# Cross attention of a perceiver block: values held in the array, probabilities of two units streamed past them, softmax scale applied before the turn

## The chip, the cores and the metric

The kernel runs as one program on the 8 cores of one Trainium2 chip. Each core has a matrix engine (TensorE: PE for the multiplications, PEld for its weight loads), a vector engine (VectorE, DVE), a scalar engine (ScalarE, ACT), a general engine (GpSimd, POOL), and a queue that only issues transfers (SyncE, SP). Engines work through their own instruction lists and meet at semaphores. Matrix results go to PSUM, 8 banks of 512 float32 columns on 128 partitions; all else lies in SBUF.

The metric is the device time of the slowest core in microseconds. Before the change it is 512.95 us, the median of three runs (512.23 to 517.83).

## The reference, cut to what matters

Six sublayers are added to a residual `x` of 4 batches x 64 rows x 1024. The change lies in the fourth, the second cross attention: 32 query heads on 4 key/value heads of width 128, 1024 context rows and the 64 latent rows as keys, so 1088 keys.

```python
hidden_states = jnp.concatenate([context, latents], axis=1)
q = (latents @ Wq).reshape(b, q_len, N_KV_HEADS, N_GROUPS, HEAD_DIM)
k = (hidden_states @ Wk).reshape(b, kv_len, N_KV_HEADS, HEAD_DIM)
v = (hidden_states @ Wv).reshape(b, kv_len, N_KV_HEADS, HEAD_DIM)
scores = jnp.einsum('bqhgd,bkhd->bhgqk', q, k) * scale
attn = jax.nn.softmax(scores.astype(jnp.float32), axis=-1).astype(q.dtype)
out = jnp.einsum('bhgqk,bkhd->bqhgd', attn, v)
out = out.reshape(b, q_len, N_HEADS * HEAD_DIM)
return out @ Wo
```

After it come self attention (`k1`, `v1`, `q1`, `wd1` below) and a feed-forward with 4-bit weights.

## The kernel before, in words

Two cores share a batch. Both compute all of it up to the last product of the feed-forward, of which each has half the columns. Float32 weights stream from HBM through a ring of 9 slots of 1 MB (`slot`, `load`); SP issues load `g` when the slot's old chunk `g - 9` has been used (`w_used`, raised by `natural_chunk`, line 183). Loads are issued in the order of `STREAM`: `wox` (16 chunks, the output projection of the cross attention), then `k1`, `v1`, `q1`, `wd1` (40 chunks).

**Units.** The cross attention runs over 16 units of two query heads. Two heads x 64 rows fill 128 partitions. For a unit n:

- `scores(n)`: 6 products of 512 columns on PE (line 743) into banks 0, 1 or 2, 3. Queries, keys, values and probabilities are split into a high and a low bfloat16 part, and three of the four cross products are taken (`PAIRS`).
- `top(n)`, `negated(n)` on DVE (lines 1407, 1412): the row maximum.
- `exponent(n)` on ACT (lines 1122, 1124): exponentials of 1024 + 64 scores, with row sums in `esum`, raises `ex_done`.
- the turn on PE (line 811): the 128 x 1088 float32 probabilities are transposed in nine blocks, in the three groups q = 0, 1, 2 of 4, 4 and 1 blocks, into banks 5, 6, 7.
- ACT copies each group as bfloat16 into `pTx[0]` (line 1152), DVE puts what is left into `pTx[1]` (line 1433).
- the value product on PE (line 821): 27 products, probabilities stationary and 128 value columns moving, into `pv_block` of bank 7.
- DVE adds the two sums, takes the reciprocal (lines 1435, 1437) and scales the product by it into `orow` (line 1443).
- `turn_out` on PE (line 792) transposes `orow`, ACT copies it to `ox` (`out_columns`, line 1129).
- `output_chunk(c)` multiplies with chunk c of `wox` (line 183), two units late.

**The order** is written out by hand, one list for each engine. PE in unit n: turn of unit n, with `turn_out(n-1)` ahead of its last group; `scores(n+2)`; `output_chunk(n-2)`; value product of unit n. ACT: copies of unit n, `out_columns(n-1)` among them, then `exponent(n+1)`. DVE: low parts of unit n, sum and reciprocal, `top(n+2)`, `negated(n+2)`, scaling of the product.

Meanwhile POOL prepares tables of the feed-forward (lines 571 to 592: per piece a transfer of its own, four TENSOR_SCALAR and two TENSOR_TENSOR instructions on SBUF). They are needed (`s3_set`) at line 923, late in the self attention.

Of the kernel before, what the change touches and what calls it, by code (L numbers as in the profile page):

```python
# [28 lines left out]
P = 128  # L29
# [77 lines left out]
def build(nc, a, y_d):  # L107
    with ExitStack() as ctx:
# [227 lines left out]
        def kv_vector(n):  # L336
# [39 lines left out]
        qx = [c3(HX * S).rearrange("p (h t) -> p h t", h=HX) for _ in range(2)]  # L376
        qrow3 = [c3(HALF, F32) for _ in range(2)]
# [9 lines left out]
        pTx = [ca3(KTX * P).rearrange("p (t c) -> p t c", t=KTX) for _ in range(2)]  # L387
        orow = [ca3(P, F32) for _ in range(2)]
        ox = ca3(HX * S, F32).rearrange("p (h t) -> p h t", h=HX)
        END_C3 = c3.at * 2  # L390
        TURN_QX = (0, 1, 5, 1)
        mx, nmax, den, rden = (column(2) for _ in range(4))
# [4 lines left out]
         px_lo, pv_done, o_ready, ot_done, ox_done) = sems(  # L397
            "xl_done qrow_done trq_done qx_hi qx_lo latkv_done latv_hi latv_lo krow_ready trk_done latk_hi "
            "latk_lo lat_done lat_kept lat_max sx_done mx_step den_step nmax_ready ex_done px_done px_hi "
            "px_lo pv_done o_ready ot_done ox_done")  # L400
# [4 lines left out]
        pv_block, out_block = bank(7)[:, 256:384], bank(7)[:, 128:256]  # L405
# [189 lines left out]
        def _(_m):  # L595
# [192 lines left out]
            def turn_out(n):  # L788
                M.wait_ge(o_ready, n + 1)
                if n >= 1:  # L790
                    M.wait_ge(ox_done, n)
                M.transpose(out_block, orow[n % 2], ident[:]).then_inc(ot_done, 1)

            def output_chunk(c):
                landed(M, FIRST["wox"] + c)
                M.wait_ge(ox_done, c + 1)
# [6 lines left out]
            for n in range(UNITS):  # L803
                M.wait_ge(ex_done, n + 1)
                for q in range(3):
                    if q == 2 and n >= 1:
                        turn_out(n - 1)
                    for kk in range(1 if q == 2 else 4):
                        kt = 4 * q + kk
                        keys = slice(kt * P, min((kt + 1) * P, NKX))  # L810
                        ins = M.transpose(key_block(q)[:, kk * P:(kk + 1) * P], probx[n % 2][:, keys], ident[:])  # L811
                    ins.then_inc(px_done, 1)
                if n + 2 < UNITS:
                    scores(n + 2)
# [12 lines left out]
            output_chunk(UNITS - 1)  # L827


# [187 lines left out]
        def _(_a):  # L1017
# [109 lines left out]
            def out_columns(n):  # L1127
                A.wait_ge(ot_done, n + 1)
                A.copy(ox[:, 2 * n:2 * n + 2, :], out_block.rearrange("p (h t) -> p h t", h=2)).then_inc(ox_done, 1)
# [15 lines left out]
            for n in range(UNITS):  # L1145
                for q in range(3):
                    A.wait_ge(px_done, 3 * n + q + 1)
                    k = 1 if q == 2 else 4
                    rows = 64 if q == 2 else P
                    if q == 2 and n >= 1:  # L1150
                        out_columns(n - 1)
                    A.copy(pTx[0][0:rows, 4 * q:4 * q + k, :], key_block(q).rearrange("p (k c) -> p k c", k=k)  # L1152
                           ).then_inc(px_hi, 1)
                if n + 1 < UNITS:
                    exponent(n + 1)
            out_columns(UNITS - 1)


# [48 lines left out]
        def _(_v):  # L1207
# [218 lines left out]
            V.wait_ge(lat_max, 2)  # L1426
            for n in range(UNITS):
                s = n % 2
                for q in range(3):
# [3 lines left out]
                    V.tensor_tensor(pTx[1][0:rows, 4 * q:4 * q + k, :], key_block(q).rearrange("p (k c) -> p k c", k=k),  # L1433
                                    pTx[0][0:rows, 4 * q:4 * q + k, :], ALU.subtract).then_inc(px_lo, 1)
                V.tensor_tensor(den[:, s:s + 1], esum[:, s, 0:1], esum[:, s, 1:2], ALU.add).then_inc(den_step, 1)
                V.wait_ge(den_step, 2 * n + 1)
                V.reciprocal(rden[:, s:s + 1], den[:, s:s + 1]).then_inc(den_step, 1)
# [225 lines left out]
```

## Time and profile before

| | |
|---|---|
| median of three runs | 512.95 us |
| span of the profiled execution, slowest core (core 4) | 506.6 us |
| spans of the eight cores | 500.7 to 506.6 us |
| PE busy | 463.5 us (91%) |
| DVE, ACT, POOL busy | 280.8, 128.3, 125.0 us |
| chain that ended last | PE 70%, DMA 17%, DVE 9% |
| the 16 units on core 4 | from 196.4 us to 293.4 us |

No time is told of the profiled execution beside its span. So 512.95 - 506.6 = 6.35 us is taken as what lies around the span. All times below count from the span's start on core 4. A row of the chain of waits says when a piece began, how long it held the chain, on which engine and line. A row of the timeline says start, duration, engine, line, operation, output and inputs.

### The profile page before, as it was taken

To read this page: it belongs to the slowest core of one execution; us is meant where nothing else is said; L and a number is where in the kernel's file an instruction comes from. 1 tells how busy PE (TensorE), PEld (TensorE's weight loads), DVE (VectorE), ACT (ScalarE), POOL (GpSimd) and SP (SyncE) were. 2 spreads that over 40 slices of the span, in tenths; PEclk is the share of its full clock that TensorE was granted. 3 is DMA by queue.
4 is the path that set the end of the run, shared out by engine and by line. 5 is a ranking of instruction groups with operands and counts; after the bars stand their busy time and mean duration, and the time that the engine had idled before them with its cause. 6 is when DMAs were issued, how large, how long until landed. Compare 5 with 4: busy or idle time off the path is not lost.

```text
span 506.6 us, 7256 instructions; the slowest of 8 cores (500.7 to 506.6 us)
## 1 busy us (share of the span) xinstructions
PE 463.5 (91%) x2957; PEld 217.5 (43%) x2957; DVE 280.8 (55%) x516; ACT 128.3 (25%) x253; POOL 125.0 (25%) x162
## 2 busy tenths in 40 slices
PE   2598999999999999999999979998879889999997
PEld 1363746736444345555566523333322242222262
DVE  2578255486331436655555321047717988787756
ACT  3384123312021244644444401121110010010000
POOL 0000000000046988888888700000000000000000
PEclk9799999999999999999999979999999989999999
DMA  8999999065389999965555769999999700000000
GB/s 233 332 336 329 340 330 315 16 204 213 105 278 316 312 321 340 362 208 187 188 181 175 258 197 309 334 343 347 343 349 339 259 1 0 1 0 2 0 1 10
DMA packets 18035, 110.35 MB, mean 218 GB/s; under 512 B 3331, under 2 KB 3763, under 8 KB 5563
## 3 DMA queue, kind: packets, MB, share of 16 engines
q1 hardware_dynamic: 16819, 104.77, 60.9%
q0 software_dynamic: 1184, 5.13, 3.5%
q8 instruction: 23, 0.38, 0.3%
q14 instruction: 9, 0.07, 0.0%
HBM read 109.76 MB, written 0.13 MB: 217 GB/s over the span
## 4 chain that ended last, share of the span: by engine, by line
PE 70%; DMA 17%; DVE 9%; ACT 1%; issue 1%; SPq 1%; DVEq 0%
PE ps L183 20%; DMA ring<-in_stream 17%; PE ps L975 8%; PE ps L310 8%; PE ps L313 7%; PE ps L821 5%; PE ps L919 5%; PE ps L743 3%; PE ps L811 3%; PE ps L1007 2%; DVE ring L1323 1%; DVE region_a L297 1%; PE ps L958 1%; PE ps L763 1%; DVE region_a L1274 1%
## 5 line engine op out<-in xcount | busy, mean ns | idle before, releaser
L183 PE MATMUL ps<-ring,xT 128*64 128x512 f32 (+1 forms) x480 | 107.2, 592 | 3.5 <-DMA ring<-in_stream 2.4
L1507 DVE TENSOR_TENSOR ring<-region_a,ps 128x459 f32<-128x459 int16 (+1 forms) x96 | 56.6, 629 | 26.1 <-PE ps L919 25.2
L310 PE MATMUL ps<-region_a 128*128 128x256 bf16 x384 | 47.2, 282 | 17.0 <-DVE region_a L297 15.0
L183 PEld LDWEIGHTS ps<-ring,xT 128*64 128x64 f32 x480 | 33.5, 139 | 61.8 <-issue 52.4
L310 PEld LDWEIGHTS ps<-region_a 128*128 128x128 bf16 x384 | 38.1, 101 | 26.6 <-DVE region_a L297 15.5
L975 PE MATMUL ps<-ring,xT 128*64 128x459 f32 (+1 forms) x192 | 47.3, 573 | 0.0
L313 PE MATMUL ps<-region_a 128*128 128x512 bf16 x192 | 45.6, 385 | 0.0
L571 POOL DMA_DIRECT2D stage<-in_s_gu x20 | 11.2, 560 | 128.8 <-DVE x L1362 123.5
L183 PE MATMUL ps<-ring,region_b 128*64 128x512 f32 x128 | 31.0, 605 | 7.0 <-DMA ring<-in_stream 6.8
L1152 ACT CAST region_a<-ps 128x512 bf16<-128x512 f32 (+1 forms) x48 | 21.4, 483 | 45.5 <-PE ps L811 45.5
L183 PE MATMUL ps<-ring,region_a 128*64 128x512 f32 x128 | 30.8, 604 | 0.0
L821 PEld LDWEIGHTS ps<-region_b,region_a 128*128 128x128 bf16 (+1 forms) x432 | 24.1, 97 | 14.8 <-issue 9.7
L1433 DVE TENSOR_TENSOR region_a<-ps,region_a 128x512 bf16<-128x512 f32 (+1 forms) x48 | 23.6, 548 | 11.7 <-ACT region_a L1152 11.7
L297 DVE TENSOR_TENSOR region_a<-ring,region_a 128x1024 bf16<-128x1024 f32 x16 | 19.0, 1222 | 19.7 <-ACT region_a L289 19.6
L821 PE MATMUL ps<-region_b,region_a 128*128 128x128 bf16 (+1 forms) x432 | 28.5, 219 | 0.8 <-DVE region_a L1433 0.8
L919 PE MATMUL ps<-region_c,region_a 96*128 96x459 bf16 (+1 forms) x96 | 28.2, 372 | 0.2 <-DVE ring L1507 0.2
L313 PEld LDWEIGHTS ps<-region_a 128*128 128x128 bf16 x192 | 18.8, 101 | 21.1 <-issue 2.9
L919 PEld LDWEIGHTS ps<-region_c,region_a 96*128 96x128 bf16 x96 | 7.0, 98 | 38.8 <-DVE ring L1507 26.3
L743 PE MATMUL ps<-region_b,region_c 128*128 128x512 bf16 x96 | 23.3, 379 | 0.0
L339 DVE TENSOR_TENSOR region_b<-ps,region_b 128x512 bf16<-128x512 f32 x16 | 10.7, 687 | 21.6 <-ACT region_b L334 21.6
L587 POOL TENSOR_SCALAR region_c<-stage 96x288 bf16<-96x288 f32 (+2 forms) x22 | 19.5, 886 | 10.5 <-DMA stage<-in_s_gu 8.0
L334 ACT CAST region_b<-ps 128x512 bf16<-128x512 f32 x16 | 9.1, 590 | 50.9 <-PE ps L310 27.9
(203 smaller groups left out, 587.4 us busy)
## 6 DMA issues: line engine op xcount, KB each, us to landing
ring<-in_stream SPq DMA_DIRECT2D x96, 1024.0 KB, 16.5
region_a<-in_qw POOLq DMA_DIRECT2D x1, 2752.0 KB, 14.1
stage<-in_s_gu POOLq DMA_DIRECT2D x19, 108.0 KB, 5.8
ring<-in_stream SPq DMA_DIRECT2D x4, 512.0 KB, 6.9
region_b<-in_qd SPq DMA_DIRECT2D x1, 512.0 KB
x<-in_x SPq DMA_DIRECT2D x1, 256.0 KB, 11.0
region_c<-in_bias SPq DMA_DIRECT2D x1, 256.0 KB
region_b<-in_qd SPq DMA_DIRECT2D x1, 176.0 KB
```

What stands on the lines that cost most here:

```text
L183: ins = M.matmul(out[half(h), 0:n], lhs(c * kts + k), w[:, k, h * n:(h + 1) * n], start=(first and k == 0), stop=(last and k == kts - 1), ...
L297: V.tensor_tensor(lo[:, c], slot(g)[:, c], hi[:, c], ALU.subtract).then_inc(split_lo_done, 1)
L310: ins = M.matmul(out[:, hh * 256:(hh + 1) * 256], wkv[w][:, k, head * P:(head + 1) * P], ctxT[a_][:, c % 2, k, :], start=(f and hh == 0), ...
L313: ins = M.matmul(out, ctxT[a_][:, c % 2, k, (r - 2) * P:(r - 1) * P], wkv[w][:, k, 512:1024], start=f, stop=l, skip_group_check=True)
L587: step(G.tensor_scalar(dst[0:96], f[0:96], 1.0, None, ALU.mult))
L743: ins = M.matmul(bank(2 * (n % 2) + q), qx[a_][:, 2 * n:2 * n + 2, :].rearrange("p h t -> p (h t)"), kx[w][:, n // 4, q * 512:(q + 1) * 51 ...
L821: ins = M.matmul(pv_block, pTx[a_][0:rows, kt, :], vx[w][0:rows, kt, (n // 4) * P:(n // 4 + 1) * P], start=(kt == 0 and pi == 0), stop=(kt ...
L919: M.matmul(bank(expand_bank(i))[0:rows, 0:w], lhs, rhs, start=True, stop=True, skip_group_check=True).then_inc(scale_spread, 1)
L975: ins = M.matmul(gu_bank(m, q)[half(jh), 0:w], xT[:, j, :], w_slot(i)[:, 0:w], start=(j == 0), stop=(j == PACK - 1), skip_group_check=True)
L1152: A.copy(pTx[0][0:rows, 4 * q:4 * q + k, :], key_block(q).rearrange("p (k c) -> p k c", k=k)).then_inc(px_hi, 1)
L1433: V.tensor_tensor(pTx[1][0:rows, 4 * q:4 * q + k, :], key_block(q).rearrange("p (k c) -> p k c", k=k), pTx[0][0:rows, 4 * q:4 * q + k, :], ...
L1507: V.tensor_tensor(w_slot(i)[0:rows, 0:w], code, bank(expand_bank(i))[0:rows, 0:w], ALU.mult).then_inc(weight_made, 1)
```

## The change

The scaling moves ahead of the turn. `scaled_probs(n)` on DVE waits for `ex_done`, adds the sums, takes the reciprocal, and multiplies the 128 x 1088 probabilities by it in place. The turn of unit n waits for that (`probs_scaled`) and no longer for `ex_done`.

The value product is taken once for two units: 27 products with a 128 x 128 block of values stationary and 256 columns of probabilities moving (128 of each unit). `pTx` holds two units; its low part moves to `region_c`. The result already has heads across and rows along, so `turn_out` and `orow` go, and `out_columns(g)` copies 256 columns at once. Output chunks come three units late. `scaled_probs(n+1)` stands on DVE behind the low parts of unit n and ahead of `top(n+2)`.

```diff
-                M.wait_ge(ex_done, n + 1)
+                M.wait_ge(probs_scaled, n + 1)
                 for q in range(3):
-                    if q == 2 and n >= 1:
-                        turn_out(n - 1)
+                    if q == 2 and n >= 2 and n % 2 == 0:
+                        M.wait_ge(ox_done, n // 2)
...
                 if n + 2 < UNITS:
                     scores(n + 2)
-                if n >= 2:
-                    output_chunk(n - 2)
+                if n >= 3:
+                    output_chunk(n - 3)
+                if n % 2 == 0:
+                    continue
                 M.wait_ge(px_lo, 3 * n + 3)
...
-                        ins = M.matmul(pv_block, pTx[a_][0:rows, kt, :], vx[w][0:rows, kt, (n // 4) * P:(n // 4 + 1) * P],
+                        ins = M.matmul(pv_block, vx[w][0:rows, kt, (n // 4) * P:(n // 4 + 1) * P], pTx[a_][0:rows, kt, :],
...
-            turn_out(UNITS - 1)
-            output_chunk(UNITS - 2)
-            output_chunk(UNITS - 1)
+            for c in range(UNITS - 3, UNITS):
+                output_chunk(c)
...
-                    if q == 2 and n >= 1:
-                        out_columns(n - 1)
...
                 if n + 1 < UNITS:
                     exponent(n + 1)
-            out_columns(UNITS - 1)
+                if n % 2:
+                    out_columns(n // 2)
...
+            def scaled_probs(n):
+                s = n % 2
+                V.wait_ge(ex_done, n + 1)
+                V.tensor_tensor(den[:, s:s + 1], esum[:, s, 0:1], esum[:, s, 1:2], ALU.add).then_inc(den_step, 1)
+                V.wait_ge(den_step, 2 * n + 1)
+                V.reciprocal(rden[:, s:s + 1], den[:, s:s + 1]).then_inc(den_step, 1)
+                V.wait_ge(den_step, 2 * n + 2)
+                V.tensor_scalar(probx[s], probx[s], rden[:, s:s + 1], None, ALU.mult).then_inc(probs_scaled, 1)
+
+            scaled_probs(0)
             for n in range(UNITS):
...
+                if n + 1 < UNITS:
+                    scaled_probs(n + 1)
                 if n + 2 < UNITS:
                     top(n + 2)
                     negated(n + 2)
-                V.wait_ge(den_step, 2 * n + 2)
-                V.wait_ge(pv_done, n + 1)
-                V.tensor_scalar(orow[s], pv_block, rden[:, s:s + 1], None, ALU.mult).then_inc(o_ready, 1)
```

On PE, in the middle of the 16 units, one unit read so before (`region_b` holds the values, `region_a` the probabilities, line 183 is the output chunk; in brackets the semaphores waited for):

```order
L811 MATMUL ps<-ident,region_a 128x128 [waits ex_done]
L811 MATMUL ps<-ident,region_a 128x128 x7
L792 MATMUL ps<-ident,region_a 128x128 [waits ox_done,o_ready]
L811 MATMUL ps<-ident,region_a 64x128
L743 MATMUL ps<-region_b,region_c 128x512 x6
L183 MATMUL ps<-ring,region_a 64x512 [waits ox_done,w_in0]
L183 MATMUL ps<-ring,region_a 64x512 x3
L821 MATMUL ps<-region_b,region_a 128x128 [waits px_lo]
L821 MATMUL ps<-region_b,region_a 128x128 x26
```

Now two units read so, an even one and the odd one behind it (of the 27 value products the first three rows are shown):

```order
L806 MATMUL ps<-ident,region_a 128x128 [waits probs_scaled]
L806 MATMUL ps<-ident,region_a 128x128 x7
L806 MATMUL ps<-ident,region_a 64x128 [waits ox_done]
L744 MATMUL ps<-region_b,region_c 128x512 x6
L183 MATMUL ps<-ring,region_a 64x512 [waits ox_done,w_in7]
L183 MATMUL ps<-ring,region_a 64x512 x3
L806 MATMUL ps<-ident,region_a 128x128 [waits probs_scaled]
L806 MATMUL ps<-ident,region_a 128x128 x7
L806 MATMUL ps<-ident,region_a 64x128
L818 MATMUL ps<-region_a,region_b 128x256 [waits px_lo]
L818 MATMUL ps<-region_a,region_b 128x256
L818 MATMUL ps<-region_c,region_b 128x256
```

Between the last turn shown and the first value product of the odd unit stand its scores and its output chunk, as in the even one. The even unit has lost its value product, so its turn and the next one are nearer to each other on PE.

On DVE one unit read so before:

```order
L1433 TENSOR_TENSOR region_a<-ps,region_a 128x512 [waits px_hi] x2
L1433 TENSOR_TENSOR region_a<-ps,region_a 64x128 [waits px_hi]
L1435 TENSOR_TENSOR st<-st 128x1
L1437 RECIPROCAL st<-st 128x1 [waits den_step]
L1407 TENSOR_REDUCE st<-ps 128x1 [waits sx_done]
L1412 TENSOR_SCALAR st<-st 128x1 [waits mx_step]
L1443 TENSOR_SCALAR region_a<-ps,st 128x128 [waits pv_done,den_step]
```

and reads so now, from the start of the 16 units (line 1397 is the maximum over the second half of the latent scores, line 1402 before):

```order
L1397 TENSOR_REDUCE st<-region_c 128x8 [waits lat_kept]
L1425 TENSOR_TENSOR st<-st 128x1 [waits ex_done,lat_max]
L1427 RECIPROCAL st<-st 128x1 [waits den_step]
L1429 TENSOR_SCALAR region_a<-region_a,st 128x1088 [waits den_step]
L1438 TENSOR_TENSOR region_c<-ps,region_a 128x4x128 [waits px_hi] x2
L1438 TENSOR_TENSOR region_c<-ps,region_a 64x128 [waits px_hi]
L1425 TENSOR_TENSOR st<-st 128x1 [waits ex_done]
L1427 RECIPROCAL st<-st 128x1 [waits den_step]
```

The first scaling stands behind the maximum of line 1397, and every sum now waits for the exponentials of the coming unit.

## Rows read from the trace of the kernel before

**Rows 1.** Chain of waits, one unit in the steady state: start us, us, what.

```profile
240.87 1.72 PE ps L821 x27
242.59 1.02 PE ps L811 x8
243.61 0.11 PE ps L792
243.72 0.11 PE ps L811
243.83 1.29 PE ps L743 x6
245.12 1.87 PE ps L183 x8
```

**Rows 2.** Chain of waits, value products of context rows, 128 x 256 moving.

```profile
85.04 10.60 PE ps L310 x96
```

**Rows 3.** Timeline, the same unit: turn, copies, low parts, sum, reciprocal.

```profile
242.52 0.85 PEld L811 LDWEIGHTS ps<-ident,region_a 128*128 128x128 f32 x8
243.21 1.07 ACT L1152 CAST region_a<-ps 128x512 bf16<-128x512 f32 x2 [3.31 <-PE ps L811]
243.83 1.48 DVE L1433 TENSOR_TENSOR region_a<-ps,region_a 128x512 bf16<-128x512 f32 x3 [0.78 <-ACT region_a L1152]
...
245.23 0.14 DVE L1435 TENSOR_TENSOR st<-st 128x1 f32<-128x1 f32 x1
245.41 0.17 DVE L1437 RECIPROCAL st<-st 128x1 f32<-128x1 f32 x1
```

**Rows 4.** Timeline, first unit: its turn, its copies, the last exponentials, DVE.

```profile
196.42 0.94 PEld L811 LDWEIGHTS ps<-ident,region_a 128*128 128x128 f32 x9
197.26 1.22 ACT L1152 CAST region_a<-ps 128x512 bf16<-128x512 f32 x3
197.26 0.69 DVE L1402 TENSOR_REDUCE st<-region_c 128x8 f32<-128x512 f32 x1
...
199.72 0.20 ACT L1124 ACTIVATION_READ_ACCUMULATOR region_a<-region_c,st 128x1 f32 x1
```

**Rows 5.** DVE forms: line, operation, shapes, count | busy us, mean ns | idle before.

```profile
L1234 DVE TENSOR_SCALAR ring<-ring,st 128x2048 f32<-128x2048 f32 x4 | 5.1, 1286 | 0.1
L1302 DVE TENSOR_TENSOR region_c<-region_c,st 128x1024 f32<-128x1024 f32 x1 | 1.2, 1225 | 0.0
L1228 DVE TENSOR_SCALAR ln<-ln,st 128x512 f32<-128x512 f32 x1 | 0.5, 487 | 0.0
```

**Rows 6.** Timeline, line 1435 on DVE beside POOL, at two places.

```profile
214.31 0.73 POOL L588 TENSOR_TENSOR stage<-stage,region_c 96x288 f32<-96x288 f32 x1
214.63 0.42 DVE L1435 TENSOR_TENSOR st<-st 128x1 f32<-128x1 f32 x1
...
226.25 0.92 POOL L587 TENSOR_SCALAR region_c<-stage 96x288 bf16<-96x288 f32 x1
226.88 0.14 DVE L1435 TENSOR_TENSOR st<-st 128x1 f32<-128x1 f32 x1
```

**Rows 7.** Stretches: engines' busy us (instructions), then granted TensorE clock, DMA share, GB/s.

```profile
240.00:265.00 25.00, 25.00 (x210) 14.50 (x204) 14.10 (x33) 11.25 (x32) 21.92 (x28) 1.00 0.56 187
293.40:298.00 4.60, 1.48 (x6) 1.01 (x6) 2.47 (x6) 0.66 (x2) 0.00 (x0) 0.75 0.79 280
298.00:300.00 2.00, 1.44 (x5) 0.60 (x6) 0.42 (x1) 0.01 (x1) 0.00 (x0) 0.50 1.03 435
```

**Rows 8.** Chain of waits: turn of unit 4, and the end of the units.

```profile
218.11 1.02 PE ps L811 x8
...
289.07 0.36 DVE region_a L1443
...
289.81 3.61 PE ps L183 x16
```

**Rows 9.** Chain of waits, self attention, one of its waits for the stream.

```profile
342.49 26.15 DMA ring<-in_stream
```

More of the change, by code:

```diff
@@ L376, in build @@
         qx = [c3(HX * S).rearrange("p (h t) -> p h t", h=HX) for _ in range(2)]
+        at_qrow3 = c3.at
         qrow3 = [c3(HALF, F32) for _ in range(2)]
@@ L386, in build @@
         probx = [ca3(NKX, F32) for _ in range(2)]
-        pTx = [ca3(KTX * P).rearrange("p (t c) -> p t c", t=KTX) for _ in range(2)]
-        orow = [ca3(P, F32) for _ in range(2)]
+        pTx = [r.rearrange("p (t c) -> p t c", t=KTX) for r in (ca3(KTX * 2 * P), Carve(region_c, at_qrow3 * 2)(KTX * 2 * P))]
         ox = ca3(HX * S, F32).rearrange("p (h t) -> p h t", h=HX)
@@ L391, in build @@
         TURN_QX = (0, 1, 5, 1)
+        assert 2 * KTX * P <= 3 * 2 * HALF
         mx, nmax, den, rden = (column(2) for _ in range(4))
@@ L396, in build @@
          latk_lo, lat_done, lat_kept, lat_max, sx_done, mx_step, den_step, nmax_ready, ex_done, px_done, px_hi,
-         px_lo, pv_done, o_ready, ot_done, ox_done) = sems(
+         px_lo, pv_done, probs_scaled, ox_done) = sems(
             "xl_done qrow_done trq_done qx_hi qx_lo latkv_done latv_hi latv_lo krow_ready trk_done latk_hi "
             "latk_lo lat_done lat_kept lat_max sx_done mx_step den_step nmax_ready ex_done px_done px_hi "
-            "px_lo pv_done o_ready ot_done ox_done")
+            "px_lo pv_done probs_scaled ox_done")
         def key_block(q):
             return bank(5 + q)[0:(64 if q == 2 else P), 0:(1 if q == 2 else 4) * P]
-        pv_block, out_block = bank(7)[:, 256:384], bank(7)[:, 128:256]
+        pv_block = bank(7)[:, 256:512]
         c4 = Carve(region_b)
@@ L786, in _ @@
             latents(1)
[L788 to L792, printed above, removed]
             def output_chunk(c):
                 landed(M, FIRST["wox"] + c)
-                M.wait_ge(ox_done, c + 1)
+                M.wait_ge(ox_done, c // 2 + 1)
                 if c == 0:
@@ L1125, in exponent, with out_columns @@
                              accum_out=esum[:, s, 1:2]).then_inc(ex_done, 1)
-            def out_columns(n):
-                A.wait_ge(ot_done, n + 1)
-                A.copy(ox[:, 2 * n:2 * n + 2, :], out_block.rearrange("p (h t) -> p h t", h=2)).then_inc(ox_done, 1)
+            def out_columns(g):
+                A.wait_ge(pv_done, g + 1)
+                A.copy(ox[:, 4 * g:4 * g + 4, :], pv_block.rearrange("p (h t) -> p h t", h=4)).then_inc(ox_done, 1)
             tables_kept(2)
@@ L1149, in _ @@
                     rows = 64 if q == 2 else P
-                    if q == 2 and n >= 1:
-                        out_columns(n - 1)
-                    A.copy(pTx[0][0:rows, 4 * q:4 * q + k, :], key_block(q).rearrange("p (k c) -> p k c", k=k)
-                           ).then_inc(px_hi, 1)
+                    A.copy(pTx[0][0:rows, 4 * q:4 * q + k, n % 2 * P:(n % 2 + 1) * P],
+                           key_block(q).rearrange("p (k c) -> p k c", k=k)).then_inc(px_hi, 1)
                 if n + 1 < UNITS:
                     exponent(n + 1)
-            out_columns(UNITS - 1)
+                if n % 2:
+                    out_columns(n // 2)
             ln_root(4)
@@ L1426, in _ @@
             V.wait_ge(lat_max, 2)
+            def scaled_probs(n):
[7 more added lines that the diff above has]
+            scaled_probs(0)
             for n in range(UNITS):
-                s = n % 2
                 for q in range(3):
@@ L1432, in _ @@
                     rows = 64 if q == 2 else P
[L1433 to L1437, printed above, removed]
+                    hi, lo = (t[0:rows, 4 * q:4 * q + k, n % 2 * P:(n % 2 + 1) * P] for t in pTx)
+                    V.tensor_tensor(lo, key_block(q).rearrange("p (k c) -> p k c", k=k), hi, ALU.subtract).then_inc(px_lo, 1)
+                if n + 1 < UNITS:
+                    scaled_probs(n + 1)
                 if n + 2 < UNITS:
```

## The prediction

> **What bounds the kernel now.** I read the page first, then the chain of waits through the 16 units, then the timeline of one unit on all engines. In the chain a unit in the steady state is PE work without a gap [rows 1]: 1.02 + 0.11 us of turn (with 0.11 us of `turn_out` between), 1.29 us of scores, 1.87 us of output chunk, and a value product of 1.72 us: 6.12 us. No other engine appears. The timeline shows the slack under it [rows 3]: the turn starts at 242.52, the copies at 243.21, the low parts end at 245.31, long before PE comes to the value product at 246.99. The next unit's exponentials end about 0.69 + 2.66 = 3.35 us after the turn's start [rows 3, 4], and the next turn starts 6.12 us after it. So ACT is hidden by over 2.5 us a unit, and PE decides. What I ask of the change is whether that stays so.
>
> Behind the units the chain is mostly the stream of weights (the piece of [rows 9] is one of three). That stream starts anew when the first `k1` chunks are used, after the residual of this stage. So what the stage ends later or earlier is passed on in full; no slack lies between. Line 1328 adds the residual directly behind the last chunk in both kernels.
>
> **PE work.** The value product falls from two times 1.72 us to one of 27 products with 256 columns. The nearest row has 96 products of this form, bfloat16, 128 x 128 against 128 x 256, in 10.60 us [rows 2]: 0.1104 us each, so 27 take 2.98 us. That gains 3.44 - 2.98 = 0.46 us a pair, 3.7 us in all. `turn_out` goes: 16 x 0.11 = 1.8 us. At the end, 0.8 us of waiting between the last value product and the chunks goes too (line 1443 at 289.07 is followed by `turn_out` and, at 289.81, the chunks [rows 8]): chunk 13 now lies there, and `out_columns(7)` copies beneath it.
>
> **The new chain.** The turn now waits for the scaling. Its price is not in the trace; the nearest rows are products of a float32 SBUF tensor with one pointer scalar: 487 ns for 512 elements, 1286 ns for 2048 [rows 5]. On the line between them 1088 elements take 0.79 us. The other end is 1.30 us, the rate of a two-tensor product (1225 ns for 1024). I take 0.79, since operation and operands are those of the first two. Sum and reciprocal ahead of it take 0.18 + 0.17 us, with a wait 0.40 [rows 3].
>
> From one turn's start to the earliest start of the next:
> - to the first copy: 243.21 - 242.52 = 0.69 us [rows 3];
> - from the first copy to the end of the next unit's exponentials: 199.92 - 197.26 = 2.66 us, from the first unit, where no `out_columns` lies between [rows 4];
> - sum, reciprocal, wait 0.40; scaling 0.79; PE's start 0.05.
>
> Together 4.59 us. In an even unit PE has 1.02 + 0.11 + 1.29 + 1.87 = 4.29 us to do, as its value product is gone. So PE waits 0.30 us in every even unit. In an odd unit it has 4.29 + 2.98 = 7.27 us, and the chain is hidden. A pair takes 4.59 + 7.27 = 11.86 us, against 12.24 before: a gain of 0.38 us.
>
> The ends of the loop cost. The first turn started at 196.42, while DVE was still at the latent maximum, which ends at 197.95 [rows 4]. Now the first scaling is queued behind it: 198.0 + 0.40 + 0.79 + 0.05 = 199.2. Units 0 and 2 have no output chunk, only 2.4 us of PE work under a chain of 4.59. In unit 1 the low parts end 2.8 us after the turn's start [rows 3], a little later now with the maximum ahead of them: 3.0 taken. So the turns start at 199.2, 203.8, then 203.8 + 3.0 + 2.98 = 209.8, 214.4, and for unit 4 at 214.4 + 7.27 = 221.65, where it was 218.11 [rows 8]. Five pairs of 11.86 lead to unit 14 at 280.95. It has no scores: 3.0 us of work under 4.59. Unit 15 starts at 285.55, its product ends at 285.55 + 3.0 + 2.98 = 291.5, and three chunks of 1.8 us (16 pieces took 3.61 [rows 8]) end at 296.95. Before, the last ended at 293.42. **That is 3.5 us later**, though PE does less.
>
> Other moved work costs nothing: `out_columns` of a pair copies in the 0.69 us before the next copies, DVE's own `orow` scaling is gone, and the one chunk more that waits for its slot at the end is fetched while the residual and the normalisation run.
>
> **A port beside POOL.** Nine scalings lie on the path (units 0, 1, 3, ... 15), and POOL is busy 21.92 of 25 us beside them [rows 7]. Twice the one-element sum of line 1435 met a POOL instruction [rows 6]: beside a TENSOR_TENSOR it took 0.42 us instead of 0.14 and ended with it; beside a TENSOR_SCALAR it took 0.14. If only POOL's two TENSOR_TENSOR of 0.73 us in a round of seven instructions hold up a scaling, the mean wait is 0.23 x 0.36 = 0.08 us; if every instruction does, 0.88 x 0.40 = 0.35 us. I take 0.2, as the scaling is neither of the two cases seen: 9 x 0.2 = 1.8 us. The Trainium skill, page "SBUF — State Buffer", section "Who interferes with whom", says that a DVE operation in a two-port mode and any GpSimd instruction exclude each other for a whole instruction, and names `tensor_scalar` among those that can. By that rule the wait would be the larger of the two; that the sum passed a POOL TENSOR_SCALAR unhindered goes against its reading for two-input operations, and for the scaling no row decides.
>
> **The clock.** Where PE had 1.48 us of work in 4.6 us, the granted clock was 0.75 on the mean and 0.50 after it, the lower level of 1.2 GHz [rows 7]. The new start leaves PE idle for 2.8 us, then for 2.2 us after 2.4 us of work. If it falls there, the turn of unit 0 or 1 takes 1.13 us longer in the chain. I take half of that, 0.5 us; the ends are nothing and 4.1 us (the first paired product at half rate as well).
>
> **Sum.** 3.5 + 1.8 + 0.5 = 5.8 us. The span of the profiled execution, 506.6, becomes 512.4; with the 6.35 us around it, 518.8, which is 5.8 us over the median of the runs shown.
>
> **Rivals.**
> - *The scaling is hidden in the even units.* It decides from the point where the chain is at most 4.29 us, 0.3 less than I sum. For it: two of its terms come from other units and shapes. Against: any port wait destroys it. Then the turns start at 199.2, 203.5, 209.5, 213.8, 221.05, five pairs take 57.8 us, and the last chunk ends at 294.6: 1.2 us later, 514.1 us, no slower than can be told. With a cheaper start it would go down to 512.
> - *POOL holds every scaling for a whole instruction.* 3.5 + 9 x 0.35 + 0.5 = 7.1 us: 520.1. For it: POOL's load and the 0.42 us. Against: the 0.14 us.
> - *The clock stays low through the first pair.* 3.5 + 1.8 + 4.1 = 9.4 us: 522.4. For it: two pauses in a row. Against: paired work behind them is dense.
> - *The scaling runs at the slow rate.* 3.5 + 9 x 0.51 + 0.5 = 8.6 us: 521.6. Only the rate of a different operation speaks for it.
>
> **How the numbers follow.** What can be told from no change is 1%, 5.1 us, so the bounds are 507.8 and 518.1. Forecast (517 to 519.4): 0.40, a third of it below 518.1. Hidden scaling: 0.20. Whole POOL instructions: 0.20. Low clock: 0.10. Slow rate: 0.05. Something unseen that makes it faster: 0.05. Slower by over 1%: 0.26 + 0.20 + 0.10 + 0.05 = 0.61. Within 1%: 0.14 + 0.19 = 0.33. Faster: 0.06. The range reaches from 514.5, within the hidden case, to 522.5, with the low clock: some 0.18 is left out.
>
> **What would show it.** In the changed profile the first turn should start near 199.2; turns should stand 4.6 to 5 us (even to odd) and 7.3 us (odd to even) apart; PE should wait for the scaling, on DVE, in each even unit; the value product should show 0.11 us apiece; the scaling 0.79 us where POOL rests, longer beside it; the chunks should end near 299. If even turns stand 4.3 us apart or less, the step on the new chain is wrong. If the stage ends 6 us later and the run is no slower, the step that passes the delay on is wrong.

## The result, and the profile after

The changed kernel took 520.2 us (median; 519.0 to 521.2), against 512.95 us before. The ratio on record is 1.0162, with a 95% interval of 1.0137 to 1.0187: 1.6% or 8.3 us slower. It is taken over more executions of the kernel before than the three ahead of the forecast, so it is not the quotient of the two medians, which are 7.3 us apart. Forecast were 518.8 us, 514.5 to 522.5. In the later runs pairs of cores were often at a granted clock of 0.92 to 0.94 instead of 0.98, whatever the kernel, so the mean span of the cores above 0.96 is given beside the ratio, or in its place where a ratio would set one clock against the other.

The experiments ran in three series, each with the kernel before beside it. Its mean spans there are 503.9 us (150 cores), 503.4 (48) and 503.8 (60), with standard errors of 0.2 to 0.4. The changed kernel has 514.7 in the executions behind the ratio (38 cores), and 512.7 (28 cores) in the third series. By that measure it costs 9 us within one series, and up to 11 us across series. The two profiled executions are 12.8 us apart: 519.4 against 506.6. Head of the page after, and its chain of waits by engine:

```profile
span 519.4 us, 6721 instructions; the slowest of 8 cores (511.4 to 519.4 us)
PE 463.8 (89%) x2708; PEld 214.1 (41%) x2725; DVE 291.3 (56%) x516; ACT 129.1 (25%) x245; POOL 130.8 (25%) x162
PE 63%; DMA 17%; DVE 11%; ACT 6%; issue 2%; SPq 1%; DVEq 0%
```

PE held 70% of the chain before and holds 63% now; DVE and ACT have taken its place. How they did so is in the chain of waits through an even unit and an odd one, which answers [rows 1] (start us, us, what):

```profile
225.87 0.60 PE ps L806 x4
...
226.50 1.22 ACT region_a L1146 x3
227.72 1.10 ACT region_a L1118 x2
228.82 0.34 ACT region_a L1120 x2
...
229.18 0.17 DVE st L1425
...
229.38 0.17 DVE st L1427
...
229.58 0.80 DVE region_a L1429
...
230.42 1.20 PE ps L806 x9
231.62 1.29 PE ps L744 x6
232.91 1.87 PE ps L183 x8
234.78 3.16 PE ps L818 x27
237.94 0.60 PE ps L806 x4
```

Read it as a loop. From 225.87 the even unit goes turn, copies (ACT, line 1146), next exponentials (1118, 1120), sum, reciprocal, scaling (DVE) and only then the next turn at 230.42: 4.55 us in the chain, 4.61 from turn to turn in an undisturbed even unit. PE's own 4.29 us lies beneath. In the odd unit PE is the chain, 7.52 us, with 3.16 us for the paired product.

The first turns and the last show what is not in this loop. The chain of the start and that of the end (rows in which an engine waited for nothing are left out, as above):

```profile
199.07 0.80 DVE region_a L1429
...
200.00 1.95 PE ps L806 x8
...
201.97 0.74 ACT region_a L1146 x2
...
204.18 0.43 DVE st L1425
...
290.02 0.74 DVE st L1425
...
291.87 1.94 PE ps L806 x9
293.81 2.76 PE ps L183 x8
296.57 3.16 PE ps L818 x27
299.73 5.33 PE ps L183 x24
...
305.08 0.70 DVE x L1323
```

Eight tiles are turned in 1.95 us at the start where it was 1.02 [rows 1]; the last turn takes 1.94 where 1.20 is usual, and its chunk 2.76 instead of 1.87. The residual (line 1323) starts at 305.08; before it was at 293.44. The stretches answer [rows 7] (engines' busy us with instructions, then granted clock, DMA share, GB/s):

```profile
198.00:200.00 2.00, 0.00 (x1) 0.03 (x1) 1.75 (x4) 0.00 (x0) 1.58 (x3) 1.00 1.08 381
200.00:202.00 2.00, 2.00 (x10) 1.89 (x11) 0.21 (x1) 0.62 (x2) 1.80 (x3) 0.50 0.92 324
...
218.00:220.00 2.00, 1.78 (x6) 0.78 (x6) 1.57 (x3) 1.73 (x5) 1.61 (x3) 0.50 0.00 0
222.00:292.00 70.00, 65.81 (x409) 36.43 (x411) 44.46 (x88) 31.45 (x83) 61.73 (x75) 1.00 0.55 184
292.00:294.00 2.00, 2.00 (x11) 1.62 (x13) 0.60 (x1) 0.95 (x2) 1.75 (x4) 0.54 0.94 397
```

PE did nothing from 198 to 200, and its clock is 0.50, the level of 1.2 GHz, from 200 on. It falls again in unit 3, after unit 2 with no product and no chunk, and in unit 15, after unit 14, which has no scores. Before, the clock was 1.00 all through the units.

**Where the 11.6 us of the stage lie** (core 4; the forecast beside it, steps from turn to turn):

| | forecast | measured | what makes the difference |
|---|---|---|---|
| first turn | 199.2 | 200.0 | 0.7: here the whole execution ran later |
| unit 0 to 1 | 4.6 | 5.72 | clock 0.86, sum and scaling beside POOL 0.3 |
| unit 1 to 2 | 6.0 | 6.0 | product 0.18, low parts as much earlier than taken |
| unit 2 to 3 | 4.6 | 4.95 | sum and scaling beside POOL 0.3 |
| unit 3 to 4 | 7.27 | 9.13 | clock 1.7, product 0.18 |
| five pairs | 59.3 | 60.84 | product 5 x 0.18, POOL 0.5 |
| unit 14 to 15 | 4.6 | 5.23 | sum and scaling beside POOL 0.6 |
| unit 15 to the end of the chunks | 11.4 | 13.2 | clock 1.6, product 0.18 |

The forecast column holds the 3.5 us of the chain and the ends; what is over it is clock 4.2, product 1.4, POOL 1.8 and the later start 0.7 us: 8.1 and 3.5 are 11.6. This is the slowest core. The others pay for the clock elsewhere: it falls in unit 0 or 1 on all eight, in unit 3 on four, in unit 15 on four.

### The profile page after: what moved, and what is told of

It is laid out like the page before. It is cut to its first block, busy times and chain, and to the rows that moved or that the text cites. A ratio compares the mean times of both kernels' runs of the same rounds, so it can differ in the third digit from the quotient of the medians.

```text
span 519.4 us, 6721 instructions; the slowest of 8 cores (511.4 to 519.4 us)
## 1 busy us (share of the span) xinstructions
PE 463.8 (89%) x2708; PEld 214.1 (41%) x2725; DVE 291.3 (56%) x516; ACT 129.1 (25%) x245; POOL 130.8 (25%) x162
## 4 chain that ended last, share of the span: by engine, by line
PE 63%; DMA 17%; DVE 11%; ACT 6%; issue 2%; SPq 1%; DVEq 0%
PE ps L183 17%; DMA ring<-in_stream 17%; PE ps L971 8%; PE ps L310 7%; PE ps L313 6%; PE ps L818 5%; PE ps L915 5%; PE ps L806 3%; PE ps L1003 2%; PE ps L744 2%; ACT region_a L1146 2%; ACT region_a L1118 2%; DVE region_a L1429 1%; DVE ring L1318 1%; DVE region_a L297 1%
## 5 line engine op out<-in xcount | busy, mean ns | idle before, releaser
L310 PE MATMUL ps<-region_a 128*128 128x256 bf16 x384 | 47.5, 283 | 16.6 <-DVE region_a L297 15.1
L313 PE MATMUL ps<-region_a 128*128 128x512 bf16 x184 | 44.5, 388 | 0.7 <-issue 0.5
L1438 DVE TENSOR_TENSOR region_c<-ps,region_a 128x512 bf16<-128x512 f32 (+1 forms) x48 | 23.9, 549 | 23.1 <-ACT region_a L1146 22.9
L806 PE MATMUL ps<-ident,region_a 128*128 128x128 f32 x144 | 21.5, 300 | 10.7 <-DVE region_a L1429 10.7
L1146 ACT CAST region_a<-ps 128x512 bf16<-128x512 f32 (+1 forms) x48 | 19.9, 480 | 23.3 <-PE ps L806 23.3
L818 PE MATMUL ps<-region_a,region_b 128*128 128x256 bf16 x144 | 24.6, 273 | 0.3 <-DVE region_c L1438 0.3
L806 PEld LDWEIGHTS ps<-ident,region_a 128*128 128x128 f32 x144 | 16.7, 148 | 18.5 <-DVE region_a L1429 14.2
L588 POOL TENSOR_SCALAR region_c<-stage 96x288 bf16<-96x288 f32 (+2 forms) x22 | 20.9, 949 | 9.1 <-DMA stage<-in_s_gu 7.8
```

What stands on the lines that cost most here:

```text
L310: ins = M.matmul(out[:, hh * 256:(hh + 1) * 256], wkv[w][:, k, head * P:(head + 1) * P], ctxT[a_][:, c % 2, k, :], start=(f and hh == 0), ...
L313: ins = M.matmul(out, ctxT[a_][:, c % 2, k, (r - 2) * P:(r - 1) * P], wkv[w][:, k, 512:1024], start=f, stop=l, skip_group_check=True)
L818: ins = M.matmul(pv_block, vx[w][0:rows, kt, (n // 4) * P:(n // 4 + 1) * P], pTx[a_][0:rows, kt, :], start=(kt == 0 and pi == 0), stop=(kt ...
L1146: A.copy(pTx[0][0:rows, 4 * q:4 * q + k, n % 2 * P:(n % 2 + 1) * P], key_block(q).rearrange("p (k c) -> p k c", k=k)).then_inc(px_hi, 1)
L1438: V.tensor_tensor(lo, key_block(q).rearrange("p (k c) -> p k c", k=k), hi, ALU.subtract).then_inc(px_lo, 1)
```

## The experiments

The theory from these rows: the cost is (1) the chain over the scaling, bare in even units and at the start, (2) what the clock takes after the pauses that it leaves, (3) what POOL adds to it. The paired product itself is a gain. The rival theory: the new form of the product, or the later chunks, cost by themselves.

**No scaling.** All of `scaled_probs` is left out, so the outputs are not normalised. The turn waits for the exponentials and, as DVE's order no longer sees to it, for the low parts of the unit before. The rest is as changed.

```diff
-                M.wait_ge(probs_scaled, n + 1)
+                M.wait_ge(ex_done, n + 1)
+                if n:
+                    M.wait_ge(px_lo, 3 * n)
```

> The changed kernel without its scaling: sum, reciprocal and product on VectorE are left out, so the probabilities stay unscaled, and the turn waits for the exponentials and the low parts of the unit before. Theory (the scaling chain in front of the turn is what costs; the paired value product itself gains): turns every 3.4 us or as PE allows, an even and an odd unit 4.29 + 7.45 = 11.74 us together against 12.24 us before, no pause over 1.1 us, no fall of the clock; the chunks end some 2.8 us earlier than in the kernel before, so 509 to 512 us. Rival (the paired value product or the later chunks cost by themselves): no faster than before, 513 to 520 us.

Measured: 0.9941 (0.9914 to 0.9969); mean span of the cores 500.8 against 503.9 before, 3.1 us less. The chain of one pair of units is PE alone:

```profile
231.97 1.13 PE ps L808 x9
233.10 1.29 PE ps L744 x6
234.39 1.87 PE ps L183 x8
236.26 3.16 PE ps L820 x27
```

A pair takes 4.29 + 7.45 = 11.74 us against 12.24 before. So the product, the chunks three units late and the missing `turn_out` together gain 3 us, and the rival theory falls as an account of the cost. One part of it holds: with a longer product and one chunk more behind it, the way from the last turn to the residual is 11.6 us instead of 9.4 (mean of eight cores).

**The scaling alone.** The kernel before, with `scaled_probs` ahead of the turn and in place of the sum and reciprocal behind the low parts; `orow` is copied.

```diff
-                M.wait_ge(ex_done, n + 1)
+                M.wait_ge(probs_scaled, n + 1)
...
-                V.tensor_scalar(orow[s], pv_block, rden[:, s:s + 1], None, ALU.mult).then_inc(o_ready, 1)
+                V.tensor_copy(orow[s], pv_block).then_inc(o_ready, 1)
```

> The kernel before with the scaling alone moved ahead of the turn; value products, their turn and the chunks stay as they were (the product is only copied). Theory (the chain shows only where a unit of PE work is shorter than it): units stay 6.12 us apart in the middle, since 6.12 us covers a chain of 4.6 to 5.2 us; the first turn comes 2.8 us later, the clock may fall once there: 515.5 to 518 us. Rival (the scaling costs in every unit, by its port or by VectorE's load): over 0.3 us a unit, 520 us and more.

Measured: 1.0102 (1.0052 to 1.0152), mean span +5.1 us, the upper end. From the fourth step on, up to the turn of unit 14, its units take 6.12 us as before: with a whole product in each, the scaling is hidden. The 5 us lie ahead of that: in the first turn, which again waits for the maximum, sum and scaling, and in three first steps of 16.6 to 18.9 us together on the eight cores, where they were 15.5.

The two halves of the change, each by itself, make -3.1 and +5.1, together +2.0. The whole costs 9 to 11, or 8.3 by the ratio. **The rest, 6 to 9 us, belongs to neither half but to their meeting**: the paired product takes from every second unit the PE work under which the scaling would be hidden.

The profiles tell where it lies (means of eight cores). In units 4 to 13 the changed kernel takes 61.0 us in its two profiles, level with the 61.2 of the kernel before, where no scaling takes 58.7: there the bare chain only eats the product's gain. From the first turn to the residual it takes 103.4 us against 97.0, and those 6.4 us lie at the ends of the loop: 3.3 to 3.9 in units 0 to 3, 0.2 in unit 14, 2.6 to 3.0 behind the last turn; the later first turn comes on top (198.5 and 195.9 in its two profiles, against 194.0).

**First scaling early.** Line 1429 for unit 0 stands ahead of a table copy, the last queries, the second maximum and the latent maximum on DVE, instead of behind them.

```diff
-            tables_kept(9)
-            queries_lo(3)
-            top(1)
-            negated(1)
-            latents_top(1)
-            V.wait_ge(lat_max, 2)
...
             scaled_probs(0)
+            tables_kept(9)
+            queries_lo(3)
+            top(1)
+            negated(1)
+            latents_top(1)
+            V.wait_ge(lat_max, 2)
```

> The changed kernel with the first scaling moved on VectorE ahead of the last two table and query steps, where VectorE is idle. Theory (the start's pause is queueing behind the latent maximum, and it is also what lets the clock fall there): the first turn follows the latent scores at once, 2.8 us sooner; the clock falls once less: 3 to 5 us under the changed kernel, 515 to 517 us. Rival (the start is regained by a longer pause behind it): no more than 1 us under the changed kernel.

Measured: 1.0071 (1.0047 to 1.0095), mean span +4.1 us: some 5 us less than the changed kernel. That is more than the 2.8 us by which the first turn had been late. On all eight cores unit 3 takes 7.45 us and unit 14 some 4.6: no fall of the clock there. On five of them it falls in unit 1 instead, which then takes 6.9 to 7.2 us in place of 6.0, as on three cores of the changed kernel. With a shorter first pause there were fewer slow stretches behind it.

**Pauses filled.** Products that nobody reads stand in PE's pauses ahead of unit 0 and in units 0, 2 and 14.

```diff
+            filler(4, 16)
...
+                if n in (0, 2):
+                    filler(4, 16)
+                elif n == 14:
+                    filler(0, 12)
```

> The changed kernel with filling products on PE (bfloat16, 128 x 256, results unused) in the pauses: 16 ahead of the first turn, 16 in unit 0, 16 in unit 2, 12 in unit 14, shorter than the pauses. Theory (the low granted clock costs about 4 us on the slowest core, in units 0, 3, 14 and 15): granted clock 1.00 from the first turn to the last chunk, 3 to 4.5 us under the changed kernel, 515.5 to 517 us. Rival (the clock falls only where PE waits anyway): within 1 us of the changed kernel, or slower.

Measured: 1.0126 (1.0078 to 1.0175), mean span +5.8 us, 3 to 5 us under the changed kernel by the spans of different series, 1.8 by the ratios. The stretches that were at 0.50 (same columns as above):

```profile
200.00:204.00 4.00, 3.45 (x26) 2.29 (x25) 2.97 (x7) 2.41 (x7) 3.75 (x4) 1.00 0.96 340
216.00:222.00 6.00, 6.00 (x41) 3.29 (x39) 4.04 (x8) 1.79 (x7) 5.33 (x6) 1.00 0.34 119
292.00:296.00 4.00, 4.00 (x28) 2.15 (x27) 0.00 (x0) 1.66 (x2) 3.58 (x6) 1.00 0.62 244
```

The clock is 1.00 in all of them, and on all eight cores through all units; unit 3 takes 7.45 us instead of 9.13. From the first turn to the residual it is 100.1 us against 103.4 (means of eight cores). Work that is worth nothing made the kernel faster: the pauses cost more than their length.

**Scaling in pieces.** Three instructions of 512, 512 and 64 elements; the first four tiles are turned behind the first.

```diff
-                V.tensor_scalar(probx[s], probx[s], rden[:, s:s + 1], None, ALU.mult).then_inc(probs_scaled, 1)
+                for c0, c1 in ((0, 512), (512, 1024), (1024, NKX)):
+                    V.tensor_scalar(probx[s][:, c0:c1], probx[s][:, c0:c1], rden[:, s:s + 1], None, ALU.mult).then_inc(probs_scaled, 1)
```

> The changed kernel, with each unit's scaling cut into three instructions (512, 512 and 64 elements); the turn of the first four tiles waits for the first piece only. Theory, that the even step of 4.61 us is the chain over the scaling: the first piece should take about 0.49 us (the row of 512 elements) instead of 0.79, so the even steps come down by 0.3 us to the 4.3 us of PE's own work, seven times 0.3, and the first turn starts 0.3 us earlier: 2 to 2.5 us under the changed kernel, a ratio to the kernel before of 1.011 to 1.012. Rival, that PE's own work (scores, chunk, clock falls) sets the even step: no gain, 1.016. Second rival, that three instructions meet POOL three times: 1.016 to 1.019, with the waits on the pieces.

Measured: mean span +6.7 us (510.1, 32 cores, against 503.4), 2 us under the changed kernel's +8.9 in the third series. The even steps of units 4 to 12 are 4.31 to 4.76 us. Where they are shortest, the chain from the turn of such a unit to the next is PE alone:

```profile
233.18 1.13 PE ps L806 x9
234.31 1.29 PE ps L744 x6
235.61 1.87 PE ps L183 x8
237.48 1.17 PE ps L806 x9
```

So where POOL is out of the way, 0.3 us less chain bring the even unit to PE's own work: the chain was the bound, and not by much. But the odd units pay: their turn now waits for the later pieces, and they take 7.47 to 7.89 us instead of 7.45. In units 4 to 13 the five even steps are 1.8 us shorter in all and the five odd ones 1.0 us longer, so only 0.8 us are gained there. From the first turn to the residual it is 101.6 us against 103.4 (means of eight cores); the rest of that gain lies in the units at the ends.

**POOL without two-tensor operations.** Its two subtractions in each piece of the tables become products with a constant, which leaves the subtractions out of the tables.

```diff
-                step(G.tensor_tensor(rest[0:96], f[0:96], dst[0:96], ALU.subtract))
+                step(G.tensor_scalar(rest[0:96], f[0:96], 1.0, None, ALU.mult))
...
-                step(G.tensor_tensor(rest[64:96], rest[64:96], dst[64:96], ALU.subtract))
+                step(G.tensor_scalar(rest[64:96], rest[64:96], 1.0, None, ALU.mult))
```

It was run twice, the second time in the third series, beside the changed kernel.

> The changed kernel, with POOL's two subtractions of two tensors in each piece of the tables replaced by products with a constant of the same size (the tables, and so the outputs, are wrong). Theory, that DVE's sum waits only beside POOL's operations on two SBUF tensors: the sum takes 0.16 us in every unit, the waits of 0.4 to 0.7 us are gone, and about 1.8 us come back: a ratio of 1.0125 to 1.0135. Rival, that any POOL instruction in flight holds DVE: the waits stay and POOL is busy longer, 1.016 to 1.018. The Trainium skill, page 'SBUF — State Buffer', section 'Who interferes with whom', would by its rule for GpSimd and two-port operations of DVE bear out the rival.

> POOL's two subtractions of two tensors in each piece of the tables replaced by products with a constant (the tables and so the outputs are wrong), again beside the changed kernel. Theory, that DVE's sum waits only beside POOL's two-tensor operations: no long sum, and 1.6 us of waits back; where the pauses get shorter and the clock falls less often, more: 3 to 4.5 us under the changed kernel in all, of which the even steps without a fall of the clock tell the first part. Rival, that POOL's products hold DVE as well: the sum or the scaling is held as before, and the two kernels differ by under 1 us.

Measured: mean span +7.0 us, and +6.3 in the third series (510.1, 16 cores), where the changed kernel had +8.9: 2.6 us less, with a standard error of 0.9, more than the first expectation and less than the second. From the first turn to the residual its two profiles show 100.8 and 101.1 us, those of the changed kernel 103.4 (means of eight cores each). One core of the changed kernel and one of this, line 1425 (count: min/median/max ns):

```profile
L1425 DVE TENSOR_TENSOR st<-st x16: 158/160/727, 198.7 to 290.0; 128x1 f32<-128x1 f32 x16
```

```profile
L1425 DVE TENSOR_TENSOR st<-st x16: 159/159/356, 193.2 to 282.1; 128x1 f32<-128x1 f32 x16
```

Over all cores of the changed kernel, 25 of the 128 sums began while POOL was in a TENSOR_TENSOR, and took 0.48 us in the median, 0.73 at most. 61 began while it was in a TENSOR_SCALAR: 0.16 in the median; only nine took 0.33 to 0.38, and POOL's instruction had begun at most 0.1 us ahead of these. The scaling takes 0.79 beside nothing, 0.83 beside a TENSOR_SCALAR, and 0.98 to 1.32 when it began under a TENSOR_TENSOR (18 times). So it is POOL's two-tensor operations that hold DVE, with a small remainder for the others. The clock falls in unit 15 on none of the 16 cores profiled, where it did on six of the changed kernel's 16. In unit 3 it falls on seven against ten, too near to each other to tell. So with shorter waits behind unit 14 the clock stayed up there.

**The changed kernel again**, unaltered, in the third series.

> The changed kernel, unaltered, as the measure for the other runs beside it. By its times it cost 1.6 hundredths (8.3 us); by the two traces the attention's output chunks end 11.6 us later and the spans of the slowest cores stand 12.8 us apart. If the traces tell the cost, the ratio should be 1.020 to 1.025; if the first times do, 1.014 to 1.019.

Measured: mean span 512.7 against 503.8: +8.9 us or 1.8%, within the second expectation. The ratio of the times, 1.0372 (1.0306 to 1.0437), is not used, for the reason given with the result. The stage reads as in the first profile: most even steps 4.61 to 4.88 us, odd ones 7.45, unit 3 at 9.1 on six cores of eight.

**Early, in pieces, filled.** The three edits at once, run twice; of the products that nobody reads 14 stand in units 0 and 2 and 9 in unit 14, and none ahead of unit 0.

> The changed kernel with three edits at once: the first unit's scaling placed ahead of DVE's work on the tables and the latent maximum, every scaling in three pieces, and products that nobody reads in PE's pauses of units 0, 2 and 14. If the cost of the change is late start + chain over the scaling + clock, its three parts should be nearly all there is: the first run alone gave 0.9 hundredths, the pieces are expected to give 0.4, the products gave 0.4, and part of the last is the same as the first's. Expected 0.999 to 1.004. Rival, a cost that none of the three touches (the value product's 117 ns, the ends of the loop): 1.007 or more.

> The changed kernel with early first scaling, scaling in three pieces, and products that nobody reads in PE's pauses of units 0, 2 and 14, again beside the changed kernel. On cores at the full clock the last turn started 88.7 us after the first, against 87.6 before, and behind it lie one chunk more and a longer product, together 2.4 us: 3.5 us over the kernel before, a ratio of 1.006 to 1.008, 6 to 8 us under the changed kernel. Rival: a cost outside the units; then it lies over 1.010.

Measured: mean span +3.5 us (506.9 against 503.4) and +2.9 (506.7 against 503.8). The first expectation, almost nothing left, was wrong: +3.5 us are 1.007, where its rival begins, a cost that none of the three touches. The second, made after its trace, holds within the error. What is left is no longer in the even units. The last turn starts 88.3 us after the first (mean of the 16 cores profiled), 87.6 before; behind it stand a product of 3.16 instead of 1.72 us and one chunk more of 1.8 us, less the 0.8 us that PE waited there before: 0.7 + 2.4 us.

**Scaling behind the product.** The paired product stays, but the probabilities are turned as they are. DVE spreads the reciprocal over a 128 x 128 tile, PE turns it (one turn of 0.11 us a unit), ACT copies it, and DVE multiplies the pair's product by it into `ox`.

```diff
+                        M.wait_ge(rt_ready, n)
+                        M.transpose(bc_block, rtile[(n - 1) % 2], ident[:]).then_inc(bc_done, 1)
...
+                V.tensor_scalar(rtile[s], ident[:], 0.0, rden[:, s:s + 1], ALU.mult, ALU.add).then_inc(rt_ready, 1)
...
+                V.tensor_tensor(ox[:, 4 * g:4 * g + 4, :], pv_block.rearrange("p (h t) -> p h t", h=4),
+                                rb.rearrange("p (h t) -> p h t", h=4), ALU.mult).then_inc(ox_done, 1)
```

> The value product stays as changed (values stationary, two units moving, no turn of the result), but the probabilities are turned unscaled: the reciprocal is spread over a 128 x 128 tile by DVE, turned by PE (one turn of 0.11 us a unit), copied to SBUF by ACT, and DVE multiplies the pair's product by it. So the turn waits for the exponentials and the low parts, not for sum, reciprocal and scaling. Theory, that the chain over the scaling is the cost: the time should be that of the run without any scaling (0.994) plus 16 turns of 0.11 us, 0.996 to 0.998. Rival, that the extra turn, copy and product come to stand in the unit's chain: 1.000 to 1.005.

Measured: mean span 503.0 (38 cores) against 503.4: 0.4 us less, with a standard error of 0.6, which neither shows the 1 to 2 us of the theory nor rules them out. A pair reads so in the chain (line 810 is the added turn):

```profile
231.31 1.02 PE ps L814 x8
232.33 0.11 PE ps L810
232.44 0.11 PE ps L814
232.55 1.29 PE ps L747 x6
233.84 1.87 PE ps L183 x8
235.71 3.16 PE ps L826 x27
```

PE is the chain again, 4.40 + 7.56 us a pair, with the added turn in it as the rival had it. From the first turn to the residual it takes 96.1 us against 97.0 (means of eight cores). Some 9 us of the change's cost are gone, with the product kept.

**The same, and latent scores moved into unit 0.** 24 products of the latent scores, with their copy and maximum, from ahead of unit 0 to behind its scores.

```diff
-            latents(1)
...
+                if n == 0:
+                    latents(1)
```

> Scaling by the product as in the earlier run (probabilities turned unscaled, the reciprocal turned in a tile of its own), and the second half of the latent scores, about 1 us of PE work, moved from ahead of unit 0 into PE's pause of unit 0, its copy and maximum with it. On undisturbed dies the earlier run's slowest core took 506.0 us against 506.7 of the kernel before, so with 1 us less at the start: 1.5 to 2 us under the kernel before, a ratio of 0.996 to 0.998. Rival: the first turn waits for something else, such as the tables' copies, and the move gives nothing: 0.998 to 1.000.

Measured: mean span 502.7 (22 cores) against 503.8: 1.1 us less, with a standard error of 0.7, where 1.5 to 2 were expected. That can't be told from the run without the move. The trace shows why: the maximum over the latent scores now lies on DVE ahead of unit 1's low parts, and the first paired product waits for them:

```profile
198.82 0.69 DVE st L1411
...
199.53 1.49 DVE region_c L1447 x3
...
201.06 3.23 PE ps L828 x27
```

Unit 1 takes 7.0 us instead of 6.1. Neither version is shown to beat the kernel before; both stand level with it.

## Why the prediction came out as it did

**Chain and steady units: held.** Forecast were 4.59 us for an even unit, 7.27 for an odd one, PE waiting for the scaling on DVE in each even unit. Undisturbed even units took 4.61, with 1.22 + 1.10 + 0.34 us on ACT and 0.17 + 0.17 + 0.80 on DVE; the odd ones 7.45. The scaling's price, taken from the line between 512 and 2048 elements, was 0.79 us and came out at 0.785 to 0.787 where nothing disturbed it. The first turn, at 199.2 in the forecast, came at 199.3 when the later start of that execution is taken off.

**The product: a term too small.** 27 x 0.1104 = 2.98 us was forecast, 3.16 measured. The 27 products are not all of [rows 2]'s form: the last three have 64 rows. On PE the first of these starts 0.20 us after the one ahead of it instead of 0.11, and so does the turn behind them (211.29 and 211.72):

```profile
211.09 0.27 PE L818 MATMUL ps<-region_c,region_b 128*128 128x256 bf16 x1
211.29 0.39 PE L818 MATMUL ps<-region_a,region_b 64*128 64x256 bf16 x2
211.52 0.27 PE L818 MATMUL ps<-region_c,region_b 64*128 64x256 bf16 x1
211.72 0.33 PE L806 MATMUL ps<-ident,region_a 128*128 128x128 f32 x1
```

The 0.11 us of a whole block held; the two gaps of 0.09 us are the 0.18. They are a part of the 1.72 us of [rows 1] too, so they were paid twice a pair before and once now. 0.18 us x 8 are 1.4 us that the sum lacked.

**The port: size right, place wrong.** 1.8 us were forecast for scalings behind POOL's instructions, about 1.8 us came, but mostly in the sum ahead of the scaling (0.26, 0.28, 0.21, 0.57 us above its 0.16) and only once in the scaling (0.24 above 0.79; the other held scalings lost 0.05 each). The Trainium skill, page "SBUF — State Buffer", section "Who interferes with whom", says that a DVE instruction with two SBUF inputs contends with any GpSimd instruction that reads SBUF. The trace bears that out beside POOL's two-tensor operations; beside its one-tensor ones 52 of 61 sums passed unheld. The rival that a POOL instruction holds every scaling fell: scalings that began under a POOL TENSOR_SCALAR took 0.83 us in the median of 91.

**The clock: the step that failed.** 0.5 us was taken, as half of one slow turn, with an upper end of 4.1. On the slowest core it took 4.2 us, at three places: unit 0, as forecast, unit 3 (1.7 us: turn and scores slowed), and unit 15 (1.6 us: turn and chunk), which the forecast had not asked about, though the chain it had drawn up shows the same pause behind unit 14. The rival of a low clock had this size, but put it all into the first pair. The run with filled pauses, at 1.00 through all units and 3.3 us shorter from the first turn to the residual, is the evidence.

**The base: a second step that failed, the other way.** Between the span and the time of an execution 6.35 us were taken, the median of three runs less one profile's span. In every later execution of any kernel it is 1.7 to 1.9 us, against the slowest core's span (521.17 against 519.4 in the profile after). The profile of before thus belongs to an execution of about 508.4 us, and the 512.95 us to slower ones. By the parts the forecast should have read 506.6 + 1.8 + 11.6 = 520.0. The stage was forecast 5.8 us too short, the base 4.6 too long, and the two cancel all but 1.2. So it is partly luck that 518.8 lies so near to 520.2. That the delay of the stage is passed on to the end held in the profiles: 11.6 us at the residual, 12.8 at the end; where the further 1.2 us come from is not shown.

**The rivals.** Hidden scaling (4.29 us in even units) fell with the 4.61, and showed itself only with the scaling in pieces (4.31). The slow rate of scaling fell with the 0.79.

What stays open: how much of the difference between 8.3 us by the ratio and 9 to 11 by spans is the series, and why the profiled execution after began its units 0.7 us later.

## What to carry to other kernels

When work is paired to save instructions, cost each half of the pair by itself: the half that loses its work lays bare the chain beneath, even if the pair's sum still favours the change. Do the same for the first and last units of the loop, which lack some of the work that hides the chain: here they hold the whole cost, and the middle of the loop none. Move a normalisation behind the product rather than ahead of a turn when the chain is the tight side. And subtract a span only from the time of its own execution; a median of other runs belongs to other executions.

## What the runs showed of the hardware that was not expected

- A pause of PE costs more than its length: after 2 us without work at 198 to 200 the granted clock was 0.50 and eight turns took 1.95 us instead of 1.02; and products that nobody reads, put into such pauses, made the kernel 2 to 5 us faster by times and spans of different series.
- A one-element sum on DVE took up to 0.73 us instead of 0.16 beside POOL's two-tensor operation, and ended 0.02 us behind it.
- It works both ways: POOL's TENSOR_SCALAR of 0.92 us took 1.27 to 1.41 where the scaling overlapped it by 0.5 us or more:

```profile
290.82 1.27 POOL L593 TENSOR_SCALAR region_c<-stage 32x288 bf16<-32x288 f32 x1
290.98 0.84 DVE L1429 TENSOR_SCALAR region_a<-region_a,st 128x1088 f32<-128x1088 f32 x1
```

- A change from 128 to 64 rows of weights cost PE 0.09 us (products 0.20 us apart instead of 0.11), and the way back as much.
